# Two-batch attention and gate kernel: the low parts of the second batch's q and k move from VectorE to GpSimd

## Chip, cores and metric

One Trainium2 chip, eight cores. Each core runs the same program on two of the sixteen batches and keeps all weights; the cores do not talk to each other. The metric is the device time of the slowest core, in microseconds. The engines are named as in the profile: PE (TensorE matmul), DVE (VectorE), ACT (ScalarE), POOL (GpSimd), SP (SyncE, which only issues DMAs here).

## What is computed

```python
# x: (16, 512, 256), ctx: (16, 64, 192); 16 heads of 16
x = x + self_attn(layer_norm(x, g1, b1), Wqkv, Wproj_sa, bproj_sa)      # causal
x = x + cross_attn(layer_norm(x, g2, b2), ctx, Wq_ca, Wkv_ca, Wproj_ca, bproj_ca)
h = layer_norm(x, g3, b3)
x = x + gelu(h @ Wff1 + bff1) @ Wff2 + bff2
tok    = ctx @ W_proj + b_proj
routed = softmax(x @ tok.T / 16) @ tok
ps_n, in_n = ln(x, g_state, beta_state), ln(routed, g_input, beta_input)
u = sigmoid([ps_n, in_n] @ W_u + b_u);  r = sigmoid([ps_n, in_n] @ W_r + b_r)
cand = tanh([r * ps_n, in_n] @ W_n + b_n)
y = ln((1 - u) * x + u * cand, g_out, beta_out)
```

All of it is float32. Where a product needs more than one pass of the rounded type gives (f32r), an operand is written as a high part (rounded) and a low part (what the rounding left), and both are multiplied.

## The kernel before

Every engine has its own order of steps, written out by hand as text: `0k.1` is step `k`, batch 0, piece 1. An engine takes its steps strictly in that order, and each step waits on counting semaphores for what it reads and for the space it writes. Batch 0 is always some way ahead of batch 1, and the two are interleaved.

**The stretch that is touched** is the self-attention of batch 0, while batch 1's q and k are made:

- `1k.0 1k.1 1q.0 1q.1` on PE project batch 1's keys and queries (L1248) into a PSUM bank each, 128x512, out of a ring of three banks.
- On ACT `queries_high` and `keys_high` (L732, L739) copy a bank, rounded, into the high part. On DVE `low` (L1009) subtracts that high part from the same bank and writes the low part.
- On SP `stack` (L486 to L489) waits first until the stacked tile is blank, which is a filling on POOL for q (`blank.1`, L546), then for the high part and the low part, and issues three DMAs for each half (two of one part, one of the other) into `q_st` or `k_st`. SP's order there is `1k.0 1k.1 0negm.0 0load_late 1q.0 1q.1 0negm.1`.
- `0max.0` to `0max.21`: PE multiplies q and k of batch 0 into one of two wide PSUM tiles (L1324, with the mask at L1331), and DVE takes the maximum of each row (L1050). The two tiles alternate, so each `max` waits for the DVE of the one before the last.
- `0split.1` on DVE (a CAST at L1069, a subtraction at L1071) follows the last maximum, `0negm.1` on PE (L1358) turns its result, and `1max.0` starts the maxima of batch 1 (L1324 into a bank). `1max.0` needs the stacked q and k of batch 1's first half.
- `0st.0` and later: PE multiplies the scores turned round (L1382) into the same two wide tiles; ACT takes the exponential (L820) into `probs`; POOL blanks what the causal mask hides (`hide`, L646); PE multiplies with v (`pv`, L1395). In PE's order: `0max.18 0st.0 0max.19 0max.20 0max.21 0st.1 0negm.1 1max.0 0st.2 0pv.0`. `0st.0` and `0st.1` fill two wide tiles each, and ACT empties each with one exponential.
- `0prepare.0` and `0prepare.1` on POOL (L656) form the low parts of the two feed-forward weights. The raw weights lie in the memory that becomes `probs`. So ACT's first exponential has this wait:

```python
if b or st >= 2:
    act.wait_ge(S["pv_used"], n("pv_used", b, st - 1))
elif st == 0:
    act.wait_ge(ff_lo, 2)          # both prepare steps of POOL are done
```

- `0split_gates.0` on POOL (L670) forms the low part of the first gate weight; ACT's `0split_gates.1` (L724 and L727) waits for it, and on ACT `1ctxT` (L759, L760) and `0st.1` stand behind. `0bias_a` and `1bias_a` on POOL (L637) add the bias of the attention's output to the residual, which is read when the attention is over.

Of the kernel before, what the change touches and what calls it, by code (L numbers as in the profile page):

```python
# [22 lines left out]
    ),  # L23
    "scalar": (
# [9 lines left out]
    ),  # L34
    "vector": (
# [17 lines left out]
    ),  # L53
    "tensor": (
# [22 lines left out]
def build(nc, x, ctx_768, w_qkv, w_ctx, w_q_ca, w_projs, w_ff1, w_ff2, w_gates, vectors, rows, out):  # L77
    f32 = mybir.dt.float32
# [8 lines left out]
    P = 128  # L87
# [20 lines left out]
    with es:  # L108
# [17 lines left out]
        wff1_hi = sb("wff1_hi", [P, NF, DFF], f32r)  # L126
        wff1_lo = sb("wff1_lo", [P, NF, DFF], f32r)
        wff2_hi = sb("wff2_hi", [P, NFF, D], f32r)
        wff2_lo = sb("wff2_lo", [P, NFF, D], f32r)


        wgates, wgates_r = sb_twice("wgates", [P, 3, 2 * NF, D])
        GATES = tuple((wgates[:, k], wgates_r[:, k]) for k in range(3))
        w_n = wgates[:, 2]

        COLS = ["g1", "b1", "g2", "b2", "g3", "b3", "g_state", "beta_state", "g_input", "beta_input",
                "btok", "b_u", "b_r", "b_n"]
# [142 lines left out]
        for name, per in [  # L280
            ("h1", NF), ("h2", NF), ("h3", NF), ("psn_done", NF), ("inn_done", NF), ("xT_done", NF),
            ("q_hi_done", NF), ("k_hi_done", NF), ("q_lo_done", NF), ("k_lo_done", NF),
            ("v_done", 2), ("ctxT_done", 1), ("k2_done", 1), ("v2_done", 2),
            ("tokT_done", NF), ("tok_done", 1),
            ("max_done", len(MAX_UNITS)), ("nm_hi_done", 2), ("nm_lo_done", 2), ("nmT_done", 2),
            ("exp_done", ST_FIRST[-1]), ("hidden", NS), ("pv_used", NG * NT),
            ("pv_turned", NG), ("sum_inv", NG), ("pv_divided", NG), ("att_done", NG // 2), ("x1_done", 2),
            ("q2_done", NF), ("q2_rounded", NF), ("k2_rounded", 1),
            ("max2_done", 2 * NT), ("nm2_hi_done", 1), ("nm2_lo_done", 1), ("nmT2_done", 1),
            ("exp2_done", NP // 2), ("pv2_turned", NG), ("sum2_inv", NG), ("pv2_divided", NG),  # L290
            ("att2_done", NG // 2), ("x2_done", 2),
            ("x_biased", 1), ("x1b_done", 1), ("x2b_done", 1), ("h3_hi_done", NF), ("h3_lo_done", NF),
            ("gelu_done", NFF), ("gelu_hi", NFF), ("gelu_lo", NFF), ("x3_done", NT),
            ("rmax_done", 1), ("rbias_done", 1), ("rexp_done", NT), ("rtotal_done", 1), ("rden_done", 1),
            ("routeT_done", 1), ("routed_done", NT), ("tr_done", NF), ("tu_done", NF), ("rp_done", NF), ("rows_hi", 1), ("rows_done", 1),
            ("psn_hi_done", NF), ("psn_lo_done", NF), ("inn_hi_done", NF), ("inn_lo_done", NF),
            ("rp_hi_done", NF), ("rp_lo_done", NF),
            ("cand_done", NT), ("diff_done", NT), ("step_done", NT), ("new_done", NT), ("gained", NT),
            ("y_done", NT),
        ]:  # L300
            sem(name, per)
# [136 lines left out]
        def _(sp):  # L438
# [41 lines left out]
            def stack(name, parts, slots, dst):  # L480

                def step(b, f):
                    blank = k_blank if name == "k" else q_blank
                    sp.wait_ge(blank, 3 if b else 1)
                    for p in range(2):
                        sp.wait_ge(S[f"{name}_{('hi', 'lo')[p]}_done"], n(f"{name}_{('hi', 'lo')[p]}_done", b, f + 1))  # L486
                        for slot in range(3):
                            if slots[slot] == p:
                                sp.dma_start(dst[b][slot:P:SLOTS, f * NP // 2:(f + 1) * NP // 2, :].bitcast(f32),  # L489
                                             parts[p][b][:, f, :].bitcast(f32))\  # L490
                                  .then_inc(S[f"{name}_stacked{f}_b{b}"], 16)
# [44 lines left out]
        def _(pool):  # L536
# [104 lines left out]
            def hide(b, st):  # L641
# [17 lines left out]
            def gates_low(b, k):  # L659

                if k < 3:
# [7 lines left out]
                    for row in range(2 * NF):  # L669
                        last = pool.tensor_tensor(first_lo[:, row], GATES[k][0][:, row], first_hi[:, row].bitcast(f32), ALU.subtract)  # L670
                    last.then_inc(gates_lo, 1)

            run("gpsimd", {"blank": blank, "rows": selector, "constants": constants, "pair": pair_columns, "prepare": prepare, "split_gates": gates_low, "hide": hide, **{f"{ln}_rstd": root(ln) for ln in NORMS},
                            "bias_a": bias(xs, bproj_sa_row, "ln1_norm", NT, "x_biased"),
                            "bias_b": bias(xs, bproj_ca_row, "ln2_norm", NT, "x1b_done"),
                            "bias_c": bias(xs, bff2_row, "ln3_norm", NT, "x2b_done")})
# [2 lines left out]
        def _(act):  # L679
# [61 lines left out]
            def values(b, i):

# [184 lines left out]
        def _(dve):  # L927
# [74 lines left out]
            def low(use, hi, lo):  # L1002

                def step(b, f):
                    dve.wait_ge(S[f"{use}_hi_done"], n(f"{use}_hi_done", b, f + 1))
                    ps = full(dve, b, (use, f))
                    if b:
                        dve.wait_ge(S[f"{use}_stacked{f}_b{b - 1}"], 16 * 3)
                    dve.tensor_tensor(lo[:, f, :], ps[:, :], hi[b][:, f, :].bitcast(f32), ALU.subtract)\  # L1009
                       .then_inc(S[f"{use}_lo_done"], 1)  # L1010
                return step
# [672 lines left out]
```

## Time and profile before

| what | us |
|---|---|
| median of 3 runs (lowest to highest) | 300.85 (300.14 to 301.56) |
| the profiled execution | 301.0 |
| its span on the slowest core, core 1 | 299.0 |
| spans of the eight cores | 294.6 to 299.0 |
| PE busy on core 1 | 261.0 (87%) |
| DVE busy | 201.3 (67%) |
| ACT busy | 143.2 (48%) |
| POOL busy | 91.5 (31%) |

The profile holds one execution. Times in it count from the first instruction of the core shown. In the rows further down each stands for one or several like instructions of an engine ("x4"): start, busy time of all of them, engine, line, operation, what it writes and reads with its shape, and in brackets how long the engine had been idle before and what ended that. About 2 us of the profiled execution's time lie outside the span.

### The profile page before, as it was taken

What the parts mean: (1) busy time and instruction counts of PE and PEld (TensorE: products, weight loads), DVE (VectorE), ACT (ScalarE), POOL (GpSimd) and SP (SyncE); (2) the same over time, 40 slices, a digit from 0 to 9 for tenths busy, and PEclk for the clock granted to TensorE, in tenths of its full rate; (3) what the DMA queues carried; (4) which work ended last, traced back from release to release, by engine and by line L of the source; (5) the groups of instructions that cost most, each with busy time, mean ns of one, the idle gap of its engine ahead of it and who ended that gap; (6) DMA issues with size and microseconds to landing.
All of it is one profiled execution on the core that took longest, in us unless ns stands there. A gap on an engine that the chain in (4) does not pass through costs nothing.

```text
span 299.0 us, 4772 instructions; the slowest of 8 cores (294.6 to 299.0 us)
## 1 busy us (share of the span) xinstructions
PE 261.0 (87%) x1764; PEld 178.2 (60%) x1764; DVE 201.3 (67%) x433; ACT 143.2 (48%) x222; POOL 91.5 (31%) x145
## 2 busy tenths in 40 slices
PE   1999998688798988988998679999999998999960
PEld 1956544335344743433554455579889976898960
DVE  4655989845757689254587943687544457599885
ACT  1045633546545267766242059940677056564320
POOL 7284693806233042635010171002310031102011
PEclk9999999758979999997999959999999999999995
DMA  5975981830100000010000000000006060000111
GB/s 163 282 264 187 323 331 38 253 144 1 72 0 2 4 0 2 7 71 0 2 0 0 0 2 1 0 0 3 0 0 213 0 213 0 2 1 0 37 35 70
DMA packets 8789, 20.36 MB, mean 68 GB/s; under 512 B 1088, under 2 KB 3392, under 8 KB 8384
## 3 DMA queue, kind: packets, MB, share of 16 engines
q1 hardware_dynamic: 8768, 20.08, 19.9%
q8 instruction: 14, 0.23, 0.3%
q14 instruction: 7, 0.06, 0.1%
HBM read 11.03 MB, written 2.62 MB: 46 GB/s over the span
## 4 chain that ended last, share of the span: by engine, by line
PE 48%; DVE 10%; ACT 4%; issue 2%; DVEq 1%; POOL 1%; ACTq 0%; POOLq 0%
PE bank L1453 5%; PE bank L1439 4%; PE bank L1236 3%; PE wide L1409 3%; PE bank L1475 3%; ACT gates L820 3%; PE bank L1479 3%; PE bank L1464 2%; PE bank L1476 2%; PE acc L1395 2%; PE bank L1426 2%; PE wide L1566 1%; PE wide L1570 1%; PE wide L1563 1%; PE bank L1260 1%
## 5 line engine op out<-in xcount | busy, mean ns | idle before, releaser
L627 POOL TENSOR_TENSOR rstd<-ve,neg_half 128x2 f32<-128x2 f32 (+1 forms) x22 | 17.5, 797 | 132.6 <-DVE ve L968 130.9
L820 ACT ACTIVATE gates<-wide 128x1024 f32<-128x1024 f32 (+2 forms) x48 | 40.3, 884 | 31.0 <-PE wide L1382 18.1
L646 POOL TENSOR_SCALAR_AFFINE_SELECT gates<-gates 128x512 f32<-128x512 f32 x32 | 20.4, 640 | 52.7 <-ACT gates L820 52.5
L1045 DVE TENSOR_REDUCE negm<-bank 128x1 f32<-128x384 f32 (+3 forms) x44 | 26.1, 636 | 13.8 <-PE bank L1331 13.7
L1382 PE MATMUL wide<-q_st,k_st_r 64*128 64x512 f32 (+3 forms) x128 | 22.6, 411 | 7.0 <-ACT gates L820 4.5
L1395 PE MATMUL acc<-gates,v_sa 128*32 128x512 f32 (+3 forms) x256 | 25.9, 493 | 1.8 <-POOL gates L646 1.5
L1050 DVE TENSOR_REDUCE negm<-wide 128x2 f32<-128x768 f32 (+3 forms) x22 | 23.8, 1120 | 2.3 <-PE wide L1331 2.2
L1382 PEld LDWEIGHTS wide<-q_st,k_st_r 64*128 64x128 f32 x128 | 11.8, 211 | 20.0 <-ACT gates L820 11.8
L637 POOL TENSOR_TENSOR xs<-xs,bias_rows 128x256 f32<-128x256 f32 x24 | 18.0, 781 | 3.8 <-DVE xh L983 2.0
L1475 PE MATMUL bank<-wff_hi,q_st 128*128 128x256 f32 x64 | 18.2, 285 | 0.0
L1479 PE MATMUL bank<-wff_hi,k_st_r 128*128 128x256 f32 x64 | 17.8, 279 | 0.0
L1476 PE MATMUL bank<-wff_lo,q_st 128*128 128x256 f32 x64 | 17.8, 279 | 0.0
L1201 DVE TENSOR_TENSOR k_st_r<-hT_a,q_st 128x512 fp32r<-128x512 f32 x16 | 12.0, 760 | 5.9 <-ACT q_st L843 5.9
L1248 PE MATMUL bank<-hT_a,gates 128*128 128x512 f32 x32 | 15.2, 608 | 0.1
L956 DVE BATCH_NORM_STATS2 stats<-xs 128x6 f32<-128x256 f32 x32 | 12.3, 416 | 4.0 <-DMA xs<-in_x 3.9
L1324 PE MATMUL wide<-k_st_r,q_st 64*128 64x128 f32 (+3 forms) x64 | 12.1, 408 | 3.3 <-DVE negm L1050 2.6
L841 ACT ACTIVATE hT_a<-bank,columns 128x512 f32<-128x512 f32 x16 | 11.1, 692 | 6.4 <-PE bank L1464 4.6
L1453 PE MATMUL bank<-gates_r,wff_hi 128*128 128x512 f32 x32 | 13.1, 411 | 0.0
L1097 DVE STREAM_TRANSPOSE xh<-acc 128x512 f32<-128x512 f32 x8 | 5.7, 713 | 11.0 <-PE acc L1395 11.0
L1324 PE MATMUL bank<-k_st_r,q_st 64*128 64x128 f32 (+3 forms) x64 | 11.2, 399 | 1.8 <-DVE negm L1045 1.7
L1058 DVE TENSOR_REDUCE negm<-bank 128x8 f32<-128x512 f32 x16 | 10.3, 683 | 3.7 <-PE bank L1348 3.7
L1453 PE MATMUL bank<-gates_r,wff_lo 128*128 128x512 f32 x32 | 12.6, 394 | 0.0
(212 smaller groups left out, 646.4 us busy)
## 6 DMA issues: line engine op xcount, KB each, us to landing
k_st_r<-gates_r SPq DMA_DIRECT2D x12, 256.0 KB, 3.7
q_st<-d_w SPq DMA_DIRECT2D x6, 512.0 KB, 4.7
gates<-in_w_ff SPq DMA_DIRECT2D x2, 1024.0 KB, 11.6
q_st<-xh_r SPq DMA_DIRECT2D x8, 256.0 KB, 5.0
wgates<-in_w_gates SPq DMA_DIRECT2D x1, 1536.0 KB, 10.9
d_w<-gates_r SPq DMA_DIRECT2D x3, 512.0 KB, 2.6
xs<-in_x SPq DMA_DIRECT2D x8, 128.0 KB, 3.3
q_st<-gates_r SPq DMA_DIRECT2D x4, 256.0 KB, 4.7
```

What stands on the lines that cost most here:

```text
L637: last = pool.tensor_tensor(tile[b][:, t, :], tile[b][:, t, :], row, ALU.add)
L646: pool.affine_select(out=block, in_=block, compare_op=ALU.is_ge, fill=0.0, base=0, pattern=[[0, HG], [1, P]], channel_multiplier=-1).then_ ...
L820: act.activation(heads.rearrange("p (r i) t -> p r i t", i=2), ps[:, :, 0:len(pairs) * w].rearrange("p i (r t) -> p r i t", t=w), ACT.Exp, ...
L1045: dve.tensor_reduce(negm[b][:, qb, e, m:m + per], ps[:, 0:per * w].rearrange("p (h w) -> p h w", w=w), AX.X, ALU.max, negate=True).then_in ...
L1050: dve.tensor_reduce(negm[b][:, qb, :, m:m + per], ps[:, :, 0:per * w].rearrange("p e (h w) -> p e h w", w=w), AX.X, ALU.max, negate=True). ...
L1324: pe.matmul(ps[e][:, at * w:at * w + w], q_st[b][rows, m, qb * P:qb * P + P], k_st[b][rows, m, 0:w], start=(at == 0), stop=False)
L1382: last = pe.matmul(ps[:, i, at * w:at * w + w], k_st[b][64 * i:64 * i + 64, m, kb * P:kb * P + P], q_st[b][64 * i:64 * i + 64, m, kb * P:T ...
L1395: last = pe.matmul(ps[j * QW:j * QW + QW, kb * P:T], v_sa[:, kb, (HG * g + j) * (DH + 1):(HG * g + j) * (DH + 1) + QW], probs[:, st % 2, j ...
L1453: pe.matmul(tiles[f][:, :], w[:, kt, f * P:f * P + P], h3_hi[b][:, kt, :], start=(kt == 0 and w is wff1_hi), stop=False)
L1475: pe.matmul(ps[:, 0:D], gT_hi[b][:, f, tokens], wff2_hi[:, f, :], start=(f == 0), stop=False)
L1476: pe.matmul(ps[:, 0:D], gT_hi[b][:, f, tokens], wff2_lo[:, f, :], start=False, stop=False)
L1479: last = pe.matmul(ps[:, 0:D], gT_lo[b][:, f, tokens], wff2_hi[:, f, :], start=False, stop=(f == NFF - 1))
```

## The change

For batch 1 alone, ACT writes after each rounded copy a second, plain copy of the bank (into the memory that later holds the low part of the second feed-forward weight, `wff2_lo`). The bank is free once that plain copy is done. POOL subtracts the high part from the plain copy and writes the low part; DVE's four subtractions for batch 1 are gone. SP waits for POOL's count instead of DVE's. `0prepare.1` on POOL, which overwrites the plain copies, waits until POOL has made all four low parts. Batch 0 is as before, and no step that stays is moved against another on its engine.

```diff
 "gpsimd": (
-    "... 1ln1_rstd.1 0prepare.0 0bias_a 0prepare.1 1blank.1 0split_gates.0 1bias_a 0hide.0 ..."
+    "... 1ln1_rstd.1 0prepare.0 1k.0 1k.1 1q.0 1q.1 0bias_a 0prepare.1 1blank.1 0split_gates.0 1bias_a 0hide.0 ..."
...
-        wff2_lo = sb("wff2_lo", [P, NFF, D], f32r)
+        wff2_plain, wff2_lo = sb_twice("wff2_lo", [P, NFF, D])
...
+            for name in ("q", "k"):
+                BANK_OF[B - 1, name, i] = [((name, i), (f"{name}_plain_done", i + 1))]
...
-    sp.wait_ge(S[f"{name}_{('hi', 'lo')[p]}_done"], n(f"{name}_{('hi', 'lo')[p]}_done", b, f + 1))
+    if b and p:
+        sp.wait_ge(S[f"{name}_lo_pooled"], f + 1)
+    else:
+        sp.wait_ge(S[f"{name}_{('hi', 'lo')[p]}_done"], n(f"{name}_{('hi', 'lo')[p]}_done", b, f + 1))
...
+            def low(use, hi, lo):                      # POOL
+                def step(b, f):
+                    pool.wait_ge(S[f"{use}_hi_done"], n(f"{use}_hi_done", b, f + 1))
+                    pool.wait_ge(S[f"{use}_plain_done"], f + 1)
+                    pool.wait_ge(S[f"{use}_stacked{f}_b{b - 1}"], 16 * 3)
+                    pool.tensor_tensor(lo[:, f, :], plain[use][:, f, :], hi[:, f, :].bitcast(f32), ALU.subtract)\
+                        .then_inc(S[f"{use}_lo_pooled"], 1)
...
             def prepare(b, w):                         # POOL
...
                 pool.wait_ge(ff_hi, w + 1)
+                if w:
+                    for name in ("q", "k"):
+                        pool.wait_ge(S[f"{name}_lo_pooled"], NF)
...
             def queries_high(b, f):                    # ACT; keys_high the same way
...
+                if b:
+                    act.activation(plain["q"][:, f, :], ps[:, :], ACT.Copy).then_inc(S["q_plain_done"], 1)
```

On POOL, the place between the two `prepare` steps and the first `hide`, before the change (`wff_lo` rows are `prepare`, `xs` rows the biases, `q_st` is `blank.1`, `gates_r` is `split_gates`, the AFFINE_SELECT rows are `hide`):

```order
35 L656 TENSOR_TENSOR wff_lo<-gates,wff_hi 128x512 x4
36 L637 TENSOR_TENSOR xs<-xs,bias_rows 128x256 x4
37 L656 TENSOR_TENSOR wff_lo<-gates,wff_hi 128x512 x4
38 L546 MEMSET q_st 128x2048
39 L670 TENSOR_TENSOR gates_r<-wgates,gates_r 128x256 x4
40 L637 TENSOR_TENSOR xs<-xs,bias_rows 128x256 x4
41 L646 AFFINE_SELECT gates<-gates 128x4x128 x4
```

The same place on POOL with the change (line numbers differ a little; the `wff_lo` that the two new rows read is the plain copy):

```order
35 L654 TENSOR_TENSOR wff_lo<-gates,wff_hi 128x512 x4
36 L640 TENSOR_TENSOR gates_r<-wff_lo,gates_r 128x512 x2
37 L640 TENSOR_TENSOR gates_r<-wff_lo,xh_r 128x512 x2
38 L622 TENSOR_TENSOR xs<-xs,bias_rows 128x256 x4
39 L654 TENSOR_TENSOR wff_lo_r<-gates,wff_hi 128x512 x4
40 L531 MEMSET q_st 128x2048
41 L668 TENSOR_TENSOR gates_r<-wgates,gates_r 128x256 x4
42 L622 TENSOR_TENSOR xs<-xs,bias_rows 128x256 x4
43 L631 AFFINE_SELECT gates<-gates 128x4x128 x4
```

Four subtractions now stand between the first and the second `prepare`, and everything from `0bias_a` on is behind them.

On ACT, from the last copies for batch 1 to the first exponentials, with the change (L739 and L730 are the rounded copies, L741 and L732 the plain ones, L822 the exponentials of `0st.0` and `0st.1`):

```order
19 L739 ACTIVATE gates_r<-bank 128x512
20 L741 ACTIVATE wff_lo<-bank 128x512
21 L851 ACT_TABLE_LOAD
22 L851 ACTIVATE table_mark<-neg_half 128x1
23 L739 ACTIVATE gates_r<-bank 128x512
24 L741 ACTIVATE wff_lo<-bank 128x512
25 L730 ACTIVATE xh_r<-bank 128x512
26 L732 ACTIVATE wff_lo<-bank 128x512
27 L730 ACTIVATE xh_r<-bank 128x512
28 L732 ACTIVATE wff_lo<-bank 128x512
29 L803 ACTIVATE hT_a<-bank 16x512
```

The plain copies are the four rows that were not there before; nothing else on ACT has moved.

## Rows read from the trace of the kernel before

**Rows 1.** Waits between 36 and 70 us: total us, times, longest us.

```profile
PEld wide L1324 <- DVE negm L1050: 6.3, 10, 0.8
```

**Rows 2.** POOL in order of time: start us, us, engine, line, operation [idle before].

```profile
40.60 4.94 POOL L656 TENSOR_TENSOR wff_lo<-gates,wff_hi 128x512 fp32r<-128x512 f32 x4
45.48 1.80 POOL L546 MEMSET q_st<- 128x2048 f32 x1
53.21 2.81 POOL L670 TENSOR_TENSOR gates_r<-wgates,gates_r 128x256 fp32r<-128x256 f32 x4 [5.92 <-ACT gates_r L724]
55.98 2.77 POOL L637 TENSOR_TENSOR xs<-xs,bias_rows 128x256 f32<-128x256 f32 x4
58.71 0.63 POOL L646 TENSOR_SCALAR_AFFINE_SELECT gates<-gates 128x512 f32<-128x512 f32 x1
```

**Rows 3.** ACT in order of time, same columns.

```profile
48.84 0.60 ACT L732 ACTIVATE xh_r<-bank 128x512 fp32r<-128x512 f32 x1 [2.67 <-PE bank L1248]
...
55.39 1.02 ACT L820 ACTIVATE gates<-wide 128x1024 f32<-128x1024 f32 x1 [2.35 <-PE wide L1382]
...
58.28 1.05 ACT L724 ACTIVATE gates_r<-wgates 128x1024 fp32r<-128x1024 f32 x1
...
60.17 0.27 ACT L759 ACTIVATE ctxT<-acc 128x128 f32<-128x128 f32 x1
60.33 0.26 ACT L760 ACTIVATE ctxT<-acc 64x128 f32<-64x128 f32 x1
61.47 0.81 ACT L820 ACTIVATE gates<-wide 128x768 f32<-128x768 f32 x1 [0.88 <-PE wide L1382]
```

**Rows 4.** DVE in order of time, same columns.

```profile
38.86 0.68 DVE L1009 TENSOR_TENSOR gates_r<-bank,gates_r 128x512 fp32r<-128x512 f32 x1
...
45.17 2.15 DVE L1069 CAST nm<-negm 128x32 fp32r<-128x32 f32 x1
...
57.97 1.23 DVE L1050 TENSOR_REDUCE negm<-wide 128x2 f32<-128x1024 f32 x1 [0.91 <-PE wide L1331]
59.45 2.36 DVE L1050 TENSOR_REDUCE negm<-wide 128x2 f32<-128x1024 f32 x2 [0.26 <-PE wide L1331]
61.85 0.18 DVE L1069 CAST nm<-negm 128x32 fp32r<-128x32 f32 x1
```

**Rows 5.** PE in order of time, same columns.

```profile
57.11 0.63 PE L1324 MATMUL wide<-k_st_r,q_st 64*128 64x512 f32 x2
...
58.43 0.80 PE L1324 MATMUL wide<-k_st_r,q_st 64*128 64x512 f32 x2 [0.51 <-ACT gates L820]
...
62.49 1.02 PE L1358 MATMUL bank<-ident,nm 128*16 128x128 f32 x4
63.44 1.11 PE L1324 MATMUL bank<-k_st_r,q_st 64*128 64x128 f32 x8
...
65.57 1.93 PE L1395 MATMUL acc<-gates,v_sa 128*32 128x512 f32 x8
```

**Rows 6.** SP's issues of DMAs in order of time.

```profile
53.30 1.19 SPq L489 DMA_DIRECT2D q_st<-xh_r  x2
55.36 0.53 SPq L489 DMA_DIRECT2D q_st<-gates_r  x1
```

**Rows 7.** DMAs into `q_st` from 36 to 75 us, issue to landing.

```profile
DMA to landing us min/median/max: 4.6/4.7/5.4
```

**Rows 8.** DMA issues of the page: KB each, median us to landing.

```profile
k_st_r<-gates_r SPq DMA_DIRECT2D x12, 256.0 KB, 3.7
```

**Rows 9.** Two stretches: PE, PEld, DVE, ACT, POOL busy, granted clock, DMA share, GB/s.

```profile
66.00:68.00 2.00, 2.00 (x12) 0.51 (x4) 0.54 (x1) 0.43 (x1) 0.00 (x0) 0.50 0.55 215
...
70.00:72.00 2.00, 1.65 (x22) 0.92 (x14) 1.01 (x2) 1.24 (x2) 1.35 (x3) 1.00 0.00 0
```

**Rows 10.** POOL and DVE late in the kernel, where both subtract or add, in order of time.

```profile
214.46 3.71 POOL L637 TENSOR_TENSOR xs<-xs,bias_rows 128x256 f32<-128x256 f32 x4
...
215.25 2.33 DVE L1201 TENSOR_TENSOR k_st_r<-hT_a,q_st 128x512 fp32r<-128x512 f32 x2 [1.54 <-ACT q_st L843]
```

More of the change, by code:

```diff
@@ L14 @@
     "gpsimd": (
[8 rows of a table removed]
+        "1blank.0 0ln1_rstd.0 0ln1_rstd.1 1ln1_rstd.0 0pair.0 0pair.1 0constants 1ln1_rstd.1 0prepare.0 1k.0 1k.1 1q.0 1q.1 0bias_a 0prepare.1 1blank.1 0split_gates.0 1bias_a 0hide.0 0hide.1 0hide.2 0hide.3 0split_gates.1 0hide.4 0hide.5 0hide.6 0hide.7 0hide.8 0hide.9 0hide.10 0hide.11 0hide.12 0hide.13 0hide.14 0hide.15 1hide.0 0ln2_rstd.0 0ln2_rstd.1 1hide.1 1hide.2 1hide.3 1hide.4 1hide.5 1hide.6 1hide.7 0split_gates.2 1hide.8 1hide.9 1hide.10 1hide.11 0bias_b 1hide.12 1hide.13 1hide.14 1hide.15 1ln2_rstd.0 1ln2_rstd.1 0ln3_rstd.0 0ln3_rstd.1 0bias_c 1bias_b 1ln3_rstd.0 1ln3_rstd.1 0split_gates.3 0psn_rstd.0 1bias_c 0psn_rstd.1 1psn_rstd.0 0rows 0inn_rstd 1psn_rstd.1 1inn_rstd 0fin_rstd.0 0fin_rstd.1 1fin_rstd.0 1fin_rstd.1 "
     ),
@@ L35 @@
     "vector": (
[17 rows of a table removed]
+        "0ln1_stat.0 0ln1_stat.1 0ln1_norm.0 1ln1_stat.0 0ln1_norm.1 1blank.0 1blank.1 0q.0 0q.1 0k.0 1ln1_stat.1 0k.1 1ln1_norm.0 1ln1_norm.1 0max.0 0max.1 0max.2 0constants 0max.3 0k2 0max.4 0max.5 0max.6 0max.7 0max.8 0max.9 0max.10 0split.0 0max.11 0max.12 0tok 0max.13 0max.14 0max.15 0max.16 0max.17 0max.18 0max.19 0max.20 0max.21 0split.1 1max.0 1max.1 1max.2 1max.3 1max.4 0norm.0 1max.5 1max.6 0norm.1 1max.7 1max.8 1max.9 1max.10 0norm.2 1max.11 1max.12 1max.13 0q2 1split.0 0norm.3 1max.14 0proj.0 0ln2_stat.0 0proj.1 1max.15 1max.16 0ln2_stat.1 1max.17 1max.18 0ln2_norm.0 1max.19 1max.20 0ln2_norm.1 1max.21 1split.1 1norm.0 1norm.1 0max2.0 0max2.1 0max2.2 1norm.2 0max2.3 0split2 1norm.3 1proj.0 1ln2_stat.0 0norm2.0 1proj.1 1ln2_stat.1 1ln2_norm.0 1ln2_norm.1 1k2 1q2 0norm2.1 0norm2.2 0norm2.3 0proj2.0 1max2.0 0ln3_stat.0 1max2.1 0ln3_norm.0 0proj2.1 1max2.2 0ln3_stat.1 1max2.3 1split2 0ln3_norm.1 0ln3T 0ff1.0 1norm2.0 0ff1.1 0ff1.2 1norm2.1 0ff1.3 1norm2.2 0ff1.4 1norm2.3 0rows 0ff1.5 1proj2.0 0ff1.6 1ln3_stat.0 0ff1.7 1proj2.1 1ln3_stat.1 1ln3_norm.0 0ff2.0 1ln3_norm.1 0ff2.1 1ln3T 0psn_stat.0 0ff2.2 0psn_stat.1 1ff1.0 1ff1.1 1ff1.2 0psn_norm.0 1ff1.3 1ff1.4 0ff2.3 1ff1.5 1ff1.6 0psn_stat.2 0route 1ff1.7 1ff2.0 0psn_stat.3 0routeT 1ff2.1 1ff2.2 1psn_stat.0 0psn_norm.1 1ff2.3 1psn_stat.1 0inn_stat 1tok 1psn_stat.2 1route 0psn_low 1psn_norm.0 1psn_stat.3 1routeT 0inn_norm 1psn_norm.1 0inn_low 1inn_stat 0rb.0 0rb.1 1inn_norm 0n.0 1psn_low 0n.1 0n.2 0n.3 0fin_stat.0 0fin_stat.1 1inn_low 0finish.0 1rb.0 1rb.1 0finish.1 1n.0 1n.1 1n.2 1fin_stat.0 1n.3 1fin_stat.1 1finish.0 1finish.1 "
     ),
@@ L134, in build @@
         w_n = wgates[:, 2]
+        plain = {name: wff2_plain[:, 4 * k:4 * k + 4, :].rearrange("p (f n) d -> p f (n d)", f=NF)
+                 for k, name in enumerate(("q", "k"))}
         COLS = ["g1", "b1", "g2", "b2", "g3", "b3", "g_state", "beta_state", "g_input", "beta_input",
@@ L282, in build @@
             ("q_hi_done", NF), ("k_hi_done", NF), ("q_lo_done", NF), ("k_lo_done", NF),
+            ("q_plain_done", 0), ("k_plain_done", 0), ("q_lo_pooled", 0), ("k_lo_pooled", 0),
             ("v_done", 2), ("ctxT_done", 1), ("k2_done", 1), ("v2_done", 2),
@@ L647, in hide @@
                                    pattern=[[0, HG], [1, P]], channel_multiplier=-1).then_inc(S["hidden"], 1)
+            def low(use, hi, lo):
[5 more added lines that the diff above has]
+                        .then_inc(S[f"{use}_lo_pooled"], 1)
+                return step
             def prepare(b, w):
@@ L671, in gates_low @@
                     last.then_inc(gates_lo, 1)
-            run("gpsimd", {"blank": blank, "rows": selector, "constants": constants, "pair": pair_columns, "prepare": prepare, "split_gates": gates_low, "hide": hide, **{f"{ln}_rstd": root(ln) for ln in NORMS},
+            run("gpsimd", {"q": low("q", q_hi[B - 1], q_lo), "k": low("k", k_hi, k_lo), "blank": blank, "rows": selector, "constants": constants, "pair": pair_columns, "prepare": prepare, "split_gates": gates_low, "hide": hide, **{f"{ln}_rstd": root(ln) for ln in NORMS},
                             "bias_a": bias(xs, bproj_sa_row, "ln1_norm", NT, "x_biased"),
@@ L739, in keys_high @@
                 act.activation(k_hi[:, f, :], ps[:, :], ACT.Copy).then_inc(S["k_hi_done"], 1)
+                if b:
+                    act.activation(plain["k"][:, f, :], ps[:, :], ACT.Copy).then_inc(S["k_plain_done"], 1)
             def values(b, i):
@@ L1006, in step @@
                     ps = full(dve, b, (use, f))
-                    if b:
-                        dve.wait_ge(S[f"{use}_stacked{f}_b{b - 1}"], 16 * 3)
                     dve.tensor_tensor(lo[:, f, :], ps[:, :], hi[b][:, f, :].bitcast(f32), ALU.subtract)\
```

25 rows, old and new, of the table SCHEDULE are left out of this document.

## The prediction

> **What bounds the kernel here.** I read the page first: PE is busy for 261 of 299 us and works through a fixed order, so whatever holds PE up is paid unless a later wait gives it back. Then the waits from 36 to 70 us, the stretch that the change touches. PE waits there for DVE's maxima more often than for anything else, ten times, 6.3 us together [rows 1]. So DVE is the engine to relieve, and the change relieves it. The timelines of POOL and ACT then show what the four subtractions are put in front of. POOL ends its second `prepare` at 45.54 and its filling at 47.28, and then has nothing to do until 53.21 [rows 2]; ACT's first exponential, which waits for that `prepare` too, starts at 55.39 and was released by PE [rows 3]. The cover of that wait is 55.39 - 45.54 = 9.85 us. The question of the whole prediction is what the new queue on POOL makes of those 9.85 us, because the four subtractions stand ahead of `0bias_a` and the second `prepare`, and the last of them cannot begin before batch 1's last q is there.
>
> **What is taken away.** Four subtractions on DVE of 0.68 us each [rows 4], 2.7 us in all, or 2.4 with the overlap at their edges. One more thing goes: at 45.17 the CAST of `0split.0` took 2.15 us where its like at 61.85 took 0.18 [rows 4]. It ended at 47.32, POOL's filling at 47.28 [rows 2]; DVE was held until POOL had done. With the change POOL is not filling at that time, so some 2 us more come free on core 1. DVE and PE could thus have `0st.0` ready up to 4 us early. I cost this gain at nothing, since what follows hides it: `0st.0` is no longer what the exponential waits for.
>
> **What is added on ACT.** Four copies of a bank, like the rounded ones, 0.60 each [rows 3]. ACT had been idle for 2.67 us before the last of those, so nothing there is late. The last q's bank is rounded at 48.84 to 49.44. PE reached it without waiting for DVE's low parts, so that time stands; the plain copy ends at 50.0.
>
> **What is added on POOL, the sum.** The nearest row to the new subtraction is `prepare`, also 128x512 from two SBUF operands: 4.94 for four, 1.24 each [rows 2]. The first three are done while POOL waits for the next. The last starts at 50.05 and ends at 51.3. Behind it `0bias_a` takes 2.77 (as its twin for batch 1) and ends at 54.05; the second `prepare` takes 4.94 and ends at 59.0. The first exponential therefore starts at 59.0 and not at 55.39: **3.6 us late**, and the 9.85 us of cover are overspent.
>
> POOL goes on without a gap: the filling 1.80 to 60.8, `0split_gates.0` 2.81 to 63.6, `1bias_a` 2.77 to 66.35, the first `hide` 0.63 to 67.0 [rows 2].
>
> **How much of the 3.6 us arrives.** Both wide tiles now lie full while ACT waits, so the second exponential follows the first at once. They end at 60.0 and 61.0. PE's `0max.20` had started at 58.43, as the second exponential ended [rows 5]; now at 61.05. DVE's maximum of `0max.19` comes 0.86 after its matmul as before (57.11 to 57.97 [rows 4, 5]), at 60.95, ends at 62.2, and the last two maxima of 2.36 end at 64.5. `0split.1` starts at 64.55 for 61.85, **2.7 us late**. Without anything else `0negm.1` would start at 65.2 and `1max.0` at 66.15, for 62.49 and 63.44 [rows 5].
>
> Three things can push `1max.0` further.
>
> First, the stacked q. SP waits for the filling, now at 60.8 and not 47.3. From there it issues two DMAs (1.19 together [rows 6]), then the low part's at 62.05, which lands 4.7 later [rows 7], at 66.75: `1max.0` is 3.3 late. The bounds: landing after 3.7, as the keys' DMAs [rows 8], gives 65.75, which PE does not notice (2.7 late); after 5.4 [rows 7] it gives 67.45 (4.0 late).
>
> Second, `0split.1` itself. At 64.55 POOL is in the middle of `1bias_a`, an unbroken run of work until 67.0. The CAST at 45.17 was held by just such a run: it came while the last `prepare` instruction ran, was not let in when that ended, and waited out the filling too [rows 2, 4]. Later in the kernel two-operand work of both engines took turns instead: POOL's four additions took 3.71 for 2.77, DVE's two subtractions 2.33 for 1.36 [rows 10]. Taking turns, the CAST waits for up to one addition, 0.69, and the subtraction behind it for up to another; I take 1.0 of the 0 to 1.4. That puts `0negm.1` at 66.2 and `1max.0` at 67.15, 3.7 late. Waiting out the whole run, the CAST ends at 67.05 for 62.03, and `1max.0` is 5.0 late.
>
> The Trainium skill, "SBUF — State Buffer", section "Who interferes with whom", says that VectorE in a two-port mode, which a cast may use, and GpSimd share one port pair, held for a whole instruction, while the other is blocked altogether. The CAST's 2.15 us agrees. By that rule alone, an instruction at a time, this place costs up to one addition per collision, which is the smaller of the two readings above.
>
> Third, ACT: `0split_gates.1` waits for POOL's 63.6, and its two copies and `1ctxT` then take 2.3 (58.28 to 60.59 before [rows 3]), so `0st.1`'s exponential starts at 65.95 for 61.47, 4.5 late. But who waits for it, `0st.2` and the second `hide`, stands behind `1max.0` in PE's order, where `0pv.0` began 2.1 us after `1max.0` [rows 5]; at 3.7 late ACT has both exponentials done by 67.5 and PE gets there at 69. The first `hide`, done at 67.0, is also in time for `0pv.0` at 69.3. These cost nothing unless `1max.0` is early.
>
> So `1max.0` is 3.7 us late, between 2.7 and 5.0. From there PE, ACT, POOL and DVE of batch 0 hang on one another in fixed order, all inputs are loaded, and nothing else is waited for; I carry the 3.7 to the end. PE's clock is the one thing that could bend it: PE ran at 0.50 of full speed, 1.2 GHz, at 66 to 68 us and at 1.00, 2.4 GHz, at 70 [rows 9], after the idling around the first exponentials. The idling now grows and the recovery shifts with it; a recovery one or two us sooner or later against the work gives or costs half of that. I take zero, and 1 us either way for the range.
>
> The sum is 301.0 (the profiled execution's own time) + 3.7 = 304.7; that execution is 0.15 above the median.
>
> **The rivals.**
>
> *DVE's relief decides, faster.* If POOL had the second `prepare` done before PE and DVE have `0st.0` ready, then the 2.4 and some of the 2 us would come through: about 301.0 - 3.5 = 297.5. For it speaks that DVE is what PE waits for in [rows 1]. Against it stands the sum on POOL: the turning point is a `prepare` that ends by about 51.5, and 50.05 is the earliest start of the last subtraction, with 8.95 of work from there. 6 in 100.
>
> *The delay is given back.* Less idling or half-speed work later in batch 0's attention, where engines wait for each other in turn, swallows all but about 1 us: 301 to 302. Against it: the waits there are for members of the same late chain. 9 in 100.
>
> *The whole run on POOL holds `0split.1`.* 301.0 + 5.0 = 306.0. For it, the boundary that the CAST did not get through at 45.5; against it, the turns taken in [rows 10]. 22 in 100.
>
> **Numbers.** My forecast, POOL's queue delays the first exponential and 2.7 to 4.2 us arrive, has 63 in 100 and gives 304.7. About 0.5% (1.5 us) is what can be told from no change. Slower by more than that: 63 + 22 less a little for the low end, 0.85; the same 0.09; faster 0.06. The range reaches from 302.0, the 2.7 less 1 for the clock, rounded up, with most of the given-back case left out below it, to 307.0, the 5.0 and the 1 for the clock.
>
> **What would show each step.** Four POOL subtractions of about 1.2 us, the last ending near 51; the second `prepare` ending near 59; ACT's first exponential starting within 0.1 us of that and released by POOL, not PE; DVE idle before `0max.19`, for some 5 us; the `0split.1` CAST longer than 0.18 and ending with a POOL instruction; SP's q DMAs issued from about 60.8; `1max.0` near 67 and everything after it as much later. I am wrong if the first exponential is still released by PE, if the POOL subtraction takes far less than 1.2 us, or if the distance between `1max.0` and the end of the program shrinks by more than a us.

## The result: slower, by more than the forecast

| | before | changed |
|---|---|---|
| median, all runs (lowest to highest) | 301.05 us (300.14 to 301.56, 4 runs) | 307.34 us (305.28 to 310.13, 4 runs) |
| profiled execution / its slowest core's span | 301.0 / 299.0 | 306.78 / 304.7 |
| spans of the eight cores | 294.6 to 299.0 | 299.4 to 304.7 |

The ratio of changed to before is 1.019, 95% interval 1.0127 to 1.0252. One of the four changed executions, 310.13, counts as slow; slow executions stand in the medians of all runs but are left out of every ratio here, and the three others have a median of 306.78. The same kernel once more on another chip gave 307.08 for 300.13, 1.0205 (1.0175 to 1.0235). So it is slower, as forecast, but by 5.7 to 6.2 us and not by 3.7; 306.78 lies at the upper end of the range, 307.0.

The page of the changed kernel (core 2, the slowest):

```profile
span 304.7 us, 4777 instructions; the slowest of 8 cores (299.4 to 304.7 us)
...
PE 263.2 (86%) x1764; PEld 178.1 (58%) x1764; DVE 199.2 (65%) x429; ACT 144.9 (48%) x226; POOL 96.6 (32%) x149
```

DVE lost 2 us of work and POOL gained 5, as ordered; the span grew by more than either. The waits between 36 and 70 us (total us, times, longest us):

```profile
DVE negm L1050 <- PE wide L1331: 9.4, 6, 5.8
ACT gates L822 <- POOL wff_lo_r L654: 6.6, 1, 6.6
PEld wide L1324 <- DVE negm L1050: 5.6, 9, 0.8
```

The last row answers to [rows 1]: the wait that the change aimed at shrank by 0.7 us. Above it stands a new one: ACT's first exponential (L822) waits 6.6 us for POOL's second `prepare` (L654), and the engine that was relieved idles 5.8 us behind it.

POOL in order of time, for [rows 2]:

```profile
49.22 1.28 POOL L640 TENSOR_TENSOR gates_r<-wff_lo,xh_r 128x512 fp32r<-128x512 f32 x1 [2.00 <-ACT xh_r L730]
50.45 2.79 POOL L622 TENSOR_TENSOR xs<-xs,bias_rows 128x256 f32<-128x256 f32 x4
53.19 4.95 POOL L654 TENSOR_TENSOR wff_lo_r<-gates,wff_hi 128x512 fp32r<-128x512 f32 x4
58.06 1.82 POOL L531 MEMSET q_st<- 128x2048 f32 x1
59.83 2.80 POOL L668 TENSOR_TENSOR gates_r<-wgates,gates_r 128x256 fp32r<-128x256 f32 x4
62.57 2.80 POOL L622 TENSOR_TENSOR xs<-xs,bias_rows 128x256 f32<-128x256 f32 x4
65.30 0.67 POOL L631 TENSOR_SCALAR_AFFINE_SELECT gates<-gates 128x512 f32<-128x512 f32 x1
```

From the last subtraction at 49.22 to the first `hide`'s end at 65.97 POOL never pauses. ACT, for [rows 3]:

```profile
48.00 0.60 ACT L730 ACTIVATE xh_r<-bank 128x512 fp32r<-128x512 f32 x1 [2.18 <-PE bank L1248]
...
58.17 1.94 ACT L822 ACTIVATE gates<-wide 128x1024 f32<-128x1024 f32 x2 [6.63 <-POOL wff_lo_r L654]
62.66 1.06 ACT L722 ACTIVATE gates_r<-wgates 128x1024 fp32r<-128x1024 f32 x1 [2.56 <-POOL gates_r L668]
```

DVE, for [rows 4]:

```profile
44.09 0.18 DVE L1069 CAST nm<-negm 128x32 fp32r<-128x32 f32 x1
...
60.27 3.53 DVE L1050 TENSOR_REDUCE negm<-wide 128x2 f32<-128x1024 f32 x3 [5.83 <-PE wide L1331]
63.83 2.18 DVE L1069 CAST nm<-negm 128x32 fp32r<-128x32 f32 x1
```

The CAST of `0split.0` is free now (0.18 for 2.15 before), that of `0split.1` held (2.18 for 0.18): 63.83 + 2.18 = 66.01, just behind POOL's pause at 65.97. PE, for [rows 5], and SP with the landing, for [rows 6, 7]:

```profile
59.24 0.79 PE L1324 MATMUL wide<-k_st_r,q_st 64*128 64x512 f32 x2 [3.96 <-ACT gates L822]
...
66.38 1.01 PE L1358 MATMUL bank<-ident,nm 128*16 128x128 f32 x4 [1.85 <-DVE nm L1071]
67.33 1.11 PE L1324 MATMUL bank<-k_st_r,q_st 64*128 64x128 f32 x8
...
69.46 1.93 PE L1395 MATMUL acc<-gates,v_sa 128*32 128x512 f32 x8
```

```profile
59.91 1.21 SPq L474 DMA_DIRECT2D q_st<-xh_r  x2
61.16 0.61 SPq L474 DMA_DIRECT2D q_st<-gates_r  x1
```

```profile
DMA to landing us min/median/max: 2.4/2.5/3.3
```

`0negm.1` (L1358) was released by DVE, and the stacked q, on its way from 61.16, was there about 3 us before `1max.0` needed it at 67.33.

The clock that PE was granted, in stretches of the same core (columns as in [rows 9]):

```profile
52.00:54.00 2.00, 1.60 (x16) 0.69 (x14) 2.00 (x3) 0.00 (x0) 2.00 (x3) 1.00 0.95 307
56.00:58.00 2.00, 0.00 (x0) 0.00 (x0) 0.00 (x0) 0.00 (x0) 2.00 (x2) 0.50 0.00 0
...
68.00:70.00 2.00, 2.00 (x18) 1.16 (x20) 0.86 (x2) 0.02 (x1) 0.00 (x0) 0.50 0.25 100
70.00:72.00 2.00, 2.00 (x18) 0.62 (x12) 0.43 (x1) 0.54 (x1) 0.00 (x0) 0.63 0.47 186
```

Full speed, 2.4 GHz, at 52; 1.2 GHz from 54.4, just ahead of the wait, until 71.5. The low stretch lasts 17.1 us on all eight cores; in the kernel before it lasted 10.2 to 13.7.

All eight cores tell one story, once times are counted from the start of batch 1's last q copy on ACT (L732 before, L730 after). Worked out from each core's timelines and span:

| core | 0 | 1 | 2 | 3 | 4 | 5 | 6 | 7 |
|---|---|---|---|---|---|---|---|---|
| before: to the first exponential | 5.95 | 6.55 | 5.97 | 6.48 | 5.95 | 5.99 | 5.95 | 5.95 |
| before: to `1max.0` | 14.00 | 14.60 | 14.01 | 14.52 | 13.99 | 14.00 | 14.01 | 14.00 |
| before: `1max.0` to the end | 232.5 | 235.5 | 232.4 | 235.6 | 235.0 | 235.5 | 235.7 | 233.2 |
| changed: to the first exponential | 10.15 | 10.16 | 10.17 | 10.16 | 10.15 | 10.16 | 10.15 | 10.15 |
| changed: to `1max.0` | 19.29 | 19.32 | 19.33 | 19.32 | 19.32 | 19.35 | 19.31 | 19.30 |
| changed: `1max.0` to the end | 232.0 | 233.6 | 237.4 | 231.7 | 234.3 | 237.3 | 233.6 | 233.6 |

On the mean `1max.0` is 5.2 us later (19.32 for 14.14), and the rest is as long as it was (234.2 for 234.4).

### The profile page after: what moved, and what is told of

It reads as the page before. It is cut to its first block, busy times and chain, and to the rows that moved or that the text cites. A ratio compares the mean times of both kernels' runs of the same rounds, so it can differ in the third digit from the quotient of the medians.

```text
span 304.7 us, 4777 instructions; the slowest of 8 cores (299.4 to 304.7 us)
## 1 busy us (share of the span) xinstructions
PE 263.2 (86%) x1764; PEld 178.1 (58%) x1764; DVE 199.2 (65%) x429; ACT 144.9 (48%) x226; POOL 96.6 (32%) x149
## 3 DMA queue, kind: packets, MB, share of 16 engines
HBM read 11.03 MB, written 2.62 MB: 45 GB/s over the span
## 4 chain that ended last, share of the span: by engine, by line
PE 49%; DVE 8%; ACT 4%; issue 2%; DVEq 1%; POOL 1%; ACTq 0%; POOLq 0%
PE bank L1453 5%; PE bank L1439 4%; PE bank L1236 3%; ACT gates L822 3%; PE wide L1409 3%; PE bank L1475 3%; PE bank L1476 2%; PE bank L1479 2%; PE bank L1464 2%; PE acc L1395 2%; PE bank L1426 2%; PE wide L1382 1%; PE wide L1566 1%; PE wide L1570 1%; PE wide L1563 1%
## 5 line engine op out<-in xcount | busy, mean ns | idle before, releaser
L822 ACT ACTIVATE gates<-wide 128x1024 f32<-128x1024 f32 (+2 forms) x48 | 40.0, 883 | 35.0 <-PE wide L1382 14.3
L1395 PE MATMUL acc<-gates,v_sa 128*32 128x512 f32 (+3 forms) x256 | 27.4, 516 | 1.7 <-POOL gates L631 1.7
L1476 PE MATMUL bank<-wff_lo_r,q_st 128*128 128x256 f32 x64 | 17.9, 279 | 0.0
L1324 PEld LDWEIGHTS wide<-k_st_r,q_st 64*128 64x128 f32 x64 | 5.9, 194 | 12.6 <-DVE negm L1050 6.5
```

The source lines that it names most:

```text
L822: act.activation(heads.rearrange("p (r i) t -> p r i t", i=2), ps[:, :, 0:len(pairs) * w].rearrange("p i (r t) -> p r i t", t=w), ACT.Exp, ...
L1324: pe.matmul(ps[e][:, at * w:at * w + w], q_st[b][rows, m, qb * P:qb * P + P], k_st[b][rows, m, 0:w], start=(at == 0), stop=False)
L1395: last = pe.matmul(ps[j * QW:j * QW + QW, kb * P:T], v_sa[:, kb, (HG * g + j) * (DH + 1):(HG * g + j) * (DH + 1) + QW], probs[:, st % 2, j ...
L1476: pe.matmul(ps[:, 0:D], gT_hi[b][:, f, tokens], wff2_lo[:, f, :], start=False, stop=False)
```

## The experiments

The theory after this: POOL's queue delays `1max.0` twice, through the first exponential and through the held CAST, and the kernel carries that to the end. Rivals: ACT's extra copies cost something; the lower clock does; DVE's relief gives something back.

**1. Both biases later, among the `hide` steps: POOL's order alone is changed.**

```
- 1q.1 0bias_a 0prepare.1 1blank.1 0split_gates.0 1bias_a 0hide.0 ...
+ 1q.1 0prepare.1 1blank.1 0split_gates.0 0hide.0 ... 0hide.5 0bias_a 0hide.6 0hide.7 1bias_a 0hide.8 ...
```

> Edit: the changed kernel with both bias additions of POOL moved behind the fifth and the seventh hide of batch 0; the four subtractions stay where they are. Theory (POOL's queue is late, and its unbroken run holds the CAST of 0split.1): the second prepare ends 2.8 us earlier, near 56.3 on a core that has the last q at 48.9, the first exponential starts there, about 0.9 later than before the change; POOL's run ends at about 61.5, before the CAST of 0split.1, which takes its 0.2 us; 1max.0 is about 1 us late and the time is 301.5 to 302.5. Rival (the subtractions on POOL and the plain copies on ACT cost in themselves, wherever the biases stand): still 305 or more.

**2. Only the second bias moved, behind `0hide.7`.** The first exponential stays where the changed kernel has it; POOL pauses earlier.

> Edit: the changed kernel with the second bias addition alone moved behind the seventh hide. Theory (two causes that add up, the late second prepare and the hold of the CAST): the first exponential is as late as in the changed kernel, but POOL's run ends near 64.2, so that the CAST of 0split.1 takes 0.2 us and not 2.2; 1max.0 comes about 2 us earlier than in the changed kernel, 304 to 305. Rival (the hold costs nothing of its own, since PE would be waiting for the stacked q at that time anyway): as the changed kernel, 306 to 307.

Measured: 1 gave 304.49 us, ratio to the kernel before 1.0035 (1.0015 to 1.0055); 2 gave 306.8, ratio 1.011 (1.0087 to 1.0132). The kernel before took 303.2 us on that chip, so on the 301 us of the expectations these are 302.1 and 304.3, both as the theory said. Core 7 of run 1, in order of time; the last q copy there starts at 49.99:

```profile
57.60 1.94 ACT L822 ACTIVATE gates<-wide 128x1024 f32<-128x1024 f32 x2 [4.07 <-POOL wff_lo_r L654]
...
62.04 0.64 POOL L631 TENSOR_SCALAR_AFFINE_SELECT gates<-gates 128x512 f32<-128x512 f32 x1
...
63.27 0.18 DVE L1069 CAST nm<-negm 128x32 fp32r<-128x32 f32 x1
...
64.85 1.11 PE L1324 MATMUL bank<-k_st_r,q_st 64*128 64x128 f32 x8
```

And core 4 of run 2, last q at 49.52:

```profile
64.08 0.67 POOL L631 TENSOR_SCALAR_AFFINE_SELECT gates<-gates 128x512 f32<-128x512 f32 x1
...
65.34 0.18 DVE L1069 CAST nm<-negm 128x32 fp32r<-128x32 f32 x1
...
66.94 1.12 PE L1324 MATMUL bank<-k_st_r,q_st 64*128 64x128 f32 x8
```

In both POOL pauses before the CAST comes, and the CAST takes 0.18. Counted from the last q, `1max.0` starts at 14.86 in run 1, 17.42 in run 2 and 19.32 in the changed kernel. So of the 5.2 us the held CAST is 19.32 - 17.42 = 1.9, the first bias's share in the first exponential's delay 17.42 - 14.86 = 2.6, and the last subtraction with the second `prepare` behind it the remaining 0.7 to 0.9. The times agree within their intervals: 1.0205, 1.011, 1.0035 are steps of 2.9, 2.3 and 1.1 us, each of 301 and each good to about 1 us.

**3. The subtraction on POOL with nothing behind it.** The plain copies go to memory that is idle then, so `0prepare.1` need not wait, and POOL's order is written around the subtractions. That memory holds two copies, not four, so ACT's copies of q wait until POOL is done with those of k.

```
- 0prepare.0 1k.0 1k.1 1q.0 1q.1 0bias_a 0prepare.1 1blank.1 0split_gates.0 ...
+ 0prepare.0 1blank.1 1k.0 0prepare.1 1k.1 1q.0 0bias_a 1q.1 0split_gates.0 ...
+ plain = (hT_a[0][:, 0, :], packed2[:, :])
```

> Edit: the plain copies are written to memory that is idle then (half of batch 0's transposed norm and the cross-attention's packing tile) and not to wff2_lo, so the second prepare needs no wait for the subtractions; POOL's order is prepare.0, blank.1, 1k.0, prepare.1, 1k.1, 1q.0, bias of batch 0, 1q.1, split_gates.0, bias of batch 1, hide.0. Theory: POOL is done with the second prepare by about 45, the first exponential is released by PE again, 0.6 to 1.0 earlier than before the change against the last q, as DVE is relieved; 299.8 to 301.0. Rival (POOL's subtraction makes q and k late whatever the order): 302 or more.

**4. No subtraction at all.** Batch 1's four low parts are left out (batch 0's are stacked in their place); no engine makes them and ACT writes no plain copies. It bounds what DVE's relief can be worth.

> Edit: batch 1's four subtractions are left out altogether (the low parts of batch 0 are stacked again, so batch 1's scores are not the reference's), with neither plain copies on ACT nor steps on POOL; everything else is as before the change. It shows what the relief of DVE is worth at most. Theory, from the trace of the changed kernel, where the matmuls of 0st.0 stood only 0.1 to 0.7 us earlier against the last q: 1max.0 about 1.2 early, 299.5 to 300.3. Rival (the relief is worth the 3.5 us that the prediction gave it): 297.5. Second rival (nothing comes through): 301.

Measured: 3 gave 302.59 us beside 303.2, ratio 0.9977 (0.9959 to 0.9995); 4 gave 302.45, ratio 0.9976 (0.9951 to 1.0001). On the 301 us of the expectations both are 300.3. In run 3 the first exponential was released by PE again, on all cores, 5.95 to 6.26 us after the last q. With the subtractions on POOL but nothing waiting behind them the kernel is 0.7 us faster than before (0.1 to 1.2), and with the work gone altogether it is no better. The relief is worth 0.7 us (0 to 1.5). In run 4 `1max.0` starts 13.15 to 14.06 after the last q; in the kernel before 13.99 to 14.60, so little of DVE's free time reaches PE.

**5. The copies on ACT alone.** The kernel before, with four plain copies that nobody reads; DVE subtracts behind the copy, so that the two do not read the bank at once.

```
+ act.activation(plain[f], ps[:, :], ACT.Copy).then_inc(S["k_plain_done"], 1)     # and for q
...
+ dve.wait_ge(S[f"{use}_plain_done"], f + 1)
```

> Edit: the kernel before with the four plain copies on ACT added and nobody reading them (DVE subtracts as before, but after the plain copy, since the two would otherwise read one bank at once). It shows what the copies cost alone. Theory (ACT is idle there): no difference beyond 0.3%, 300.5 to 302 where the kernel before takes 301. Rival (the copies hold up ACT, the banks or DVE): 1 to 3 us slower.

It gave 302.12 us, ratio 1.0067 (1.0038 to 1.0096): a miss, so the same copies were made again of the rounded part in SBUF, with no one waiting for them.

```
+ act.wait_ge(S["k_hi_done"], n("k_hi_done", b, f + 1))                            # and for q
+ act.activation(plain[f], k_hi[:, f, :].bitcast(f32), ACT.Copy)
```

> The kernel before, with four extra copies on ACT that nobody reads, this time of the rounded high part in SBUF behind a wait of ACT for its own copy, so that neither the bank nor DVE waits for them. If ACT's copies cost nothing in themselves and the 0.67% of the first version came from DVE waiting for the copy of the bank: ratio within 0.998 to 1.002. If the copies themselves delay batch 0 on ACT: 1.004 to 1.008 again.

This gave 300.86 beside 301.59, ratio 0.998 (0.9951 to 1.0009). DVE of the first version (core 2), then of the second (core 1):

```profile
42.64 0.69 DVE L1016 TENSOR_TENSOR gates_r<-bank,gates_r 128x512 fp32r<-128x512 f32 x1 [1.03 <-ACT packed L745]
...
45.63 1.72 DVE L1076 CAST nm<-negm 128x32 fp32r<-128x32 f32 x1
```

```profile
41.73 0.69 DVE L1016 TENSOR_TENSOR gates_r<-bank,gates_r 128x512 fp32r<-128x512 f32 x1 [0.37 <-ACT gates_r L743]
```

The cost went with the copy of the bank: in the first version DVE waited 1.03 us for it where it waits 0.37 in the second, as in the kernel before. Copies that nobody waits for cost nothing that can be told from noise.

**6. The changed kernel with PE kept busy.** Multiplications of the identity by itself, into a bank that `0negm.1` will use, stand in PE's gaps around the first exponentials; 24 of them behind `0st.0`, where PE waits for POOL. They add work and change no result; each shows as two instructions in the rows.

```
+ def fill(b, use):
+     for _ in range(FILL[use]):
+         pe.matmul(TILES[ring][k][:, 0:P], ident[:, :], ident[:, :], start=True, stop=True)
+ FILL = {max15: 2, max16: 2, max17: 2, max18: 2, max19: 24, max21: 2, st1: 3, st3: 3}
```

> Edit: the changed kernel with idle matmuls on PE (identity by identity into a free bank, their result is not read) in the gaps before the last maxima and 24 of them while the first exponential is waited for. The order and POOL are as in the changed kernel. Theory (the lateness has a second part, PE at half clock for 17.1 us where it was 10.2 to 13.7): the half-clock stretch that begins near 55 us goes or shrinks, and the time is 1.5 to 3 us below the changed kernel of this group. Rival (the clock costs nothing, only the late queue on POOL counts): as the changed kernel, within 0.5 us, or later by what the idle matmuls take.

**7. The same with 13 in place of 24.**

> The changed kernel with the idle multiplications in PE's gaps, but 13 in place of 24 while the first exponential is awaited, so that PE is no longer held past the wait (24 took 5.62 us, some 2 us too long). If the low clock explains about a third of the loss and the overrun hid part of it: ratio to the kernel before between 1.003 and 1.009, granted clock 0.96 or more on all cores. If the overrun cost nothing, because 1max.0 is held by DVE's CAST anyway: 1.010 to 1.014, as with 24. If the idle multiplications gain only by standing in the wait and not by the clock: 1.015 or more.

The changed kernel itself ran beside 6:

> Edit: none, the changed kernel once more, so that the others of this group stand beside it on one chip and its ratio gets a narrower interval. Expected 1.015 to 1.021 of the kernel before; in the traces 1max.0 starts 4.7 to 5.3 us later against batch 1's last rounded q than before.

Measured: 6 gave 304.01, ratio 1.0123 (1.0097 to 1.0148), beside 307.08, ratio 1.0205, for the changed kernel, whose `1max.0` starts 19.31 to 19.35 us after the last q there too; 7, on another chip, 307.77 beside 301.59, ratio 1.0189 (1.0137 to 1.024). PE of run 6 (core 7) and a stretch with its clock:

```profile
56.42 5.62 PE L1315 MATMUL bank<-ident 128*128 128x128 f32 x48
...
67.60 0.66 PE L1335 MATMUL bank<-k_st_r,q_st 64*128 64x128 f32 x8
...
68.77 1.06 PE L1407 MATMUL acc<-gates,v_sa 128*32 128x512 f32 x8
```

```profile
68.00:70.00 2.00, 2.00 (x26) 0.91 (x24) 1.29 (x2) 0.39 (x2) 0.27 (x1) 1.00 0.10 41
```

The granted clock stays at 1.00, and `1max.0` takes 0.66 for the changed kernel's 1.11, `0pv.0` 1.06 for 1.93. The start of `1max.0` hardly moved: 18.96 to 18.98 after the last q on all cores. What follows it takes 231.8 us on the mean of the eight cores, not 234.2, and the two ratios differ by some 2.5 us. Only a part of that is the low stretch itself. With the filling and without it, some cores have the clock at 1.00 from 74 to 170 us, as core 6 of run 6 and core 3 of the changed kernel, and others do not, as core 2 of the changed kernel:

```profile
74.00:170.00 96.00, 84.02 (x655) 43.92 (x653) 68.00 (x148) 50.18 (x68) 28.44 (x44) 1.00 0.03 13
...
74.00:170.00 96.00, 84.32 (x666) 44.16 (x660) 67.24 (x146) 51.24 (x69) 30.24 (x46) 1.00 0.03 13
...
74.00:170.00 96.00, 86.81 (x644) 44.07 (x642) 62.34 (x133) 50.87 (x68) 29.57 (x45) 0.93 0.03 13
```

Behind `1max.0` the cores with 1.00 take 230.8 to 231.4 us in run 6 (cores 0, 3 and 6) and 231.7 and 232.0 in the changed kernel (cores 3 and 0), so the stretch itself costs 0.8 us. At least a part of the rest goes with later stretches at the low clock: between 74 and 170 us they last 41 us in the changed kernel, added up over the eight cores, and 24 in run 6. Why they are fewer with the filling is not shown.

Run 7 (core 7): DVE and PE, then the clock:

```profile
65.54 2.60 DVE L1070 CAST nm<-negm 128x32 fp32r<-128x32 f32 x1
...
68.52 1.01 PE L1369 MATMUL bank<-ident,nm 128*16 128x128 f32 x4 [2.40 <-DVE nm L1072]
69.46 1.11 PE L1335 MATMUL bank<-k_st_r,q_st 64*128 64x128 f32 x8
```

```profile
70.00:72.00 2.00, 2.00 (x18) 1.29 (x20) 0.73 (x2) 0.15 (x1) 0.00 (x0) 0.50 0.18 74
```

With 13 the first gap was filled and the maxima came 2 us sooner, but the CAST then took 2.60 us up to the same pause of POOL, PE idled 2.40 us behind it, and the clock fell there instead: 0.50 from 67.2 to 74.0, on the dense work of `1max.0` and `0pv.0`. On cores 4 to 7, where the clock is at 1.00 from there to 171 us, what follows `1max.0` takes 231.5 to 231.9 all the same. I had expected a gain from the shorter fill; its time falls where the expectation put "not by the clock", but the rows show that the clock did fall. With 24 PE had been kept busy past this second wait.

**8. Filled gaps where nothing is late.** Run 3's kernel with idle multiplications in nine gaps (19 in all), later once more on another chip, there beside the kernel before with ten in four gaps and nothing else changed.

```
+ FILL = {max15: 2, max16: 2, max17: 2, max18: 2, st0: 1, st1: 4, max20: 2, st2: 2, st3: 2}   # run 3's kernel
+ FILL = {st1: 4, max20: 2, st2: 2, st3: 2}                                                   # the kernel before
```

> Edit: the kernel with the plain copies elsewhere and the POOL order rearranged (e3), plus idle matmuls on PE in the gaps before the last maxima and around the first exponentials, into a free bank. Theory: the half-clock stretch near 55 us shrinks, and the time falls 1.5 to 3 us below e3, 0.988 to 0.993 of the kernel before. Rival (the gaps are too short for them, or they delay the real matmuls): as e3, 0.998, or slower.

> The best version so far again, on the same chip as the fill alone: 0.994 to 0.998. The difference to the fill alone is what the subtraction on POOL is worth where nothing waits behind it; by the version with the subtractions left out, no more than 0.7 us.

> The kernel before with ten idle multiplications in four gaps of PE around the first exponentials and nothing else changed. If the best version so far (0.9959) owes its gain to the clock alone, with nothing from the subtraction on POOL: ratio 0.993 to 0.998 here too. If it needs the subtraction on POOL in other memory: 0.998 to 1.002.

Run 3's kernel filled gave 299.46, ratio 0.9959 (0.9937 to 0.9981), and on the other chip 298.78, ratio 0.9891 (0.9847 to 0.9935): faster than both kernels, by less than was expected on the first chip and by more on the second; why the chips differ is not known. The kernel before, filled, gave 300.21, ratio 0.994 (0.9898 to 0.9983), as expected if the clock alone gains. So the kernel before had a gain of about this size to win without the change; whether the subtraction on POOL adds to it stays open, since on the second chip the two intervals overlap. What the rows show is regularity: `1max.0` starts 13.61 to 13.63 after the last q on all cores of the one, 12.81 to 15.44 on those of the other.

## Why the prediction was right in direction and short in size

- **The queue on POOL: right.** The last subtraction took 1.28 us (1.24 forecast), the second `prepare` followed the bias, and ACT's first exponential was released by POOL, 10.15 to 10.17 us after the last q; the forecast, 59.0 - 48.84, was 10.16.
- **The delay against before: short by half a microsecond.** The forecast started from core 1, the slowest, where the first exponential had come 6.55 after the last q. On six cores it came at 5.95 to 5.99, so it is 4.2 us late there and not 3.6, and 4.1 on the mean of all. Cores 1 and 3 are the ones whose CAST of `0split.0` had been held 2.1 us; the changed kernel frees that CAST on all cores (0.18), which evens them out and gains nothing, since the exponential no longer waits for PE.
- **Taking turns: the step that failed.** I took 1.0 of 0 to 1.4 us for the CAST of `0split.1`, from [rows 10]. It was held 2.17 to 2.21 us on every core, from the middle of `1bias_a` past the ends of several POOL instructions, until POOL paused. The rival with the whole run, at 22 in 100, put `1max.0` at 68.45 - 48.84 = 19.6 after the last q; measured are 19.3, for the 18.3 of my forecast. The row that decided was the one I set aside, the CAST at 45.17 in [rows 4]; [rows 10] show two two-operand instructions, which is another case. That the time still came out inside the range is in part luck: the forecast's own 2.7 to 4.2 us were exceeded, and the upper end held because it was set by this rival's 5.0 us and 1 us for the clock. (The lower end does not follow from its sum: 2.7 less 1 gives 302.7, not 302.0. Nothing hangs on it.)
- **The Trainium skill,** "SBUF — State Buffer", section "Who interferes with whom", has the shared port pair held for a whole instruction and the other engine blocked. Blocking is what the rows show; but 2.18 us is three times one of POOL's additions (2.80 / 4 = 0.70), and it ends with POOL's run and not with an instruction. The CAST of the kernel before had passed such an end too: the last `prepare` ended at 45.54, the CAST at 47.32 behind the filling. So by the rule the CAST would have been let in sooner, and here the measurement decides.
- **The stacked q: mis-sized, without effect.** It landed in 2.5 us, not 4.7, and `1max.0` did not wait for it.
- **DVE's relief hidden: right, but "up to 4 us" was far too much.** With the subtractions gone altogether it is 0.7 us (run 4). The rows show why: PE's first multiplication of `0st.0` stands 5.35 us after the last q in the changed kernel, and before it stood there too on six cores, at 5.95 and 5.87 on cores 1 and 3.
- **ACT's copies at nothing: right.** Copies that nobody waits for cost nothing (run 5's second version), and run 3, whose copies hold the bank as the change's do, is no slower than the kernel before.
- **The clock at zero: right as a change, wrong as a thing to pass over.** The low stretch grew, but the growth lay mostly over waiting; behind `1max.0` the kernels take 234.2 and 234.4. On cores alike in their later clock the stretch itself costs 0.8 us in the changed kernel (run 6). Filling the gaps, with the later stretches that it spares, was worth some 2.5 us there and 1.8 (0.5 to 3.1) in the kernel before.
- **What stays open.** 5.2 us of `1max.0`'s delay are shown. The ratios of 1.019 and 1.0205 make 5.7 to 6.2 us. In the profiled executions, the slowest core beside the slowest (core 2 beside core 1 before), `1max.0` is 4.7 us later against the last q, the last q comes 0.8 sooner, and what follows `1max.0` is 1.9 longer (237.4 for 235.5): 5.8 for a difference of the spans of 5.7. The 1.9 go with the clock, which on the slowest cores, 2 and 5, was low again later, for 13.6 us between 74 and 170 where it was 6.8 on core 1 before. The same stretch on core 2 and on core 3 (231.7 behind `1max.0`) shows it:

```profile
90.00:100.00 10.00, 9.65 (x82) 3.92 (x82) 6.36 (x11) 5.05 (x7) 2.67 (x4) 0.73 0.00 0
...
90.00:100.00 10.00, 9.01 (x105) 4.67 (x102) 7.46 (x13) 5.13 (x7) 3.17 (x5) 1.00 0.01 2
```

  0.73 on core 2, 1.00 on core 3. Why the low clock came back on those two cores, and whether the change makes it come back more often, was not settled.

## What to carry to other kernels

Before work is moved to an idle engine, read what stands behind it in that engine's queue, and count its idle time only from when the moved work can start: of 9.85 us of cover 5.3 were left when the last subtraction's input was there, and it and the work queued behind it took 8.95. A short VectorE cast that falls into an unbroken GpSimd run should be costed to that run's end, so leave a pause in the run ahead of it. And when the engine that bounds the kernel waits, price its clock behind the wait as well: in the kernel before, filling the gaps was worth 1.8 us (0.5 to 3.1), and leaving the four subtractions out altogether 0.7 (0 to 1.5).

## What the hardware showed that was not expected

The CAST of 128x32, 0.18 us when free, was kept out over several instruction boundaries of GpSimd: 2.17 to 2.21 us in the changed kernel, 2.58 to 2.62 in run 7, where it came sooner and left at the same pause. It is no single case: in the fourteen profiles 123 casts on VectorE met running GpSimd work, 33 of them with the end of a GpSimd instruction in between, and every one ended 0.03 to 0.15 us after the unbroken run did. And the granted clock stayed at 1.00 through PE's longest wait where 24 useless multiplications filled it (run 6), while with 13 it fell at the next wait (run 7).
